# Clears of two slots, block 1's reads and the remaining loads put at other places in the schedule

### What does this kernel compute?

```python
v = (values @ Wv.T).reshape(N, Lv, HEADS, HEAD_DIM)
k = (keys @ Wk.T).reshape(N, Lk, HEADS, HEAD_DIM)
q = (query @ Wq.T).reshape(N, Lq, HEADS, HEAD_DIM)
energy = jnp.einsum('nqhd,nkhd->nhqk', q, k)
attn = jax.nn.softmax(energy / jnp.sqrt(jnp.float32(D)), axis=3)
out = jnp.einsum('nhql,nlhd->nqhd', attn, v).reshape(N, Lq, D)
x = x + _L0_xattn_ref(ctx_1024, ctx_1024, _layernorm(x, axis=-1), ...)
...
```

### What was edited?

POOL's first four clears of slot one move from step -25 to -24 and wait for both of block 0's later q parts. The five clears of slot two move from steps 1 to 5 to steps -7.5 to -3, that of `hid` from 20 to -2. `read_k` of block 1 moves from -6.5 to -4.5, its `read_q` from -5.5 to -4 (the transpose of the first unit's maxima, `max_t`, stands at -5.5). `add_bo` of blocks 0 and 1 moves from -10 and -8.5 to -5 and -4. The second loads move from -21 to -14 and wait for block 0's reads; the six remaining loads move from -5, -4.5, -1, 1, 3, 4 to -1, -0.5, 1, 2, 4, 5.

```diff
@@ -49,12 +49,12 @@
         at.setdefault(round(2 * step), []).append(task)
 
     for piece in range(4):
-        add(-25, "clear", 1, piece)
+        add(-24, "clear", 1, piece)
     add(-20.5, "clear", 0, 4)
     add(-13, "clear", 1, 4)
-    for piece in range(CLEARS):
-        add(1 + piece, "clear", 2, piece)
-    add(20, "clear", SLOTS, 0)
+    for piece, step in enumerate((-7.5, -6.5, -5, -4, -3)):
+        add(step, "clear", 2, piece)
+    add(-2, "clear", SLOTS, 0)
     for k, (layer, b) in enumerate(BLOCKS):
         s = -12.5 if k == 1 else PER_BLOCK * k - 28
         old = k - SLOTS if k >= SLOTS else None
@@ -74,14 +74,14 @@
             add(s + 3.5, "proj_q", k, 0)
             add(s + 3.5, "split_q", k, 0)
             add(s + 4, "write_q" if k >= EXPANDED else "move_q", k, 0)
-            add(s + 4 if k >= EXPANDED else -10, "add_bo", k, 0)
+            add(s + 4 if k > 1 else -5 + k, "add_bo", k, 0)
         v = max(s + 5, free + 1) if k >= EXPANDED else -17
         add(v, "proj_v", k, 0)
         add(v + 1, "proj_v", k, 1)
         if k >= EXPANDED:
-            add(max(s + 6, free), "read_k", k, 0)
+            add(max(s + 6, free) if k > 1 else -4.5, "read_k", k, 0)
             if layer == 0:
-                add(max(s + 7, free), "read_q", k, 0)
+                add(max(s + 7, free) if k > 1 else -4, "read_q", k, 0)
         e = PER_BLOCK * (k + 1)
         add(e + 1, "out_t", k, 0)
         add(e + 1.5, "out_t", k, 1)
@@ -137,8 +137,8 @@
     for u in range(UNITS):
         add(KT * (u + 1) - LEAD / 2, "split_max", u, 0)
         add(KT * (u + 1) - LEAD / 2 + 2.5, "max_t", u, 0)
-    add(-21, "load_second", 0, 0)
-    for n, step in enumerate((-5, -4.5, -1, 1, 3, 4)):
+    add(-14, "load_second", 0, 0)
+    for n, step in enumerate((-1, -0.5, 1, 2, 4, 5)):
         add(step, "load_rest", 0, n)
     add(9, "mask", 0, 0)
     add(10, "mask", 0, 1)
@@ -377,6 +377,7 @@
                 for task in TASKS.get(half, []):
                     kind, k, t = task
                     if kind == "load_second":
+                        sp.wait_ge(kq_read[0], KQ_READ[0])
                         sp.dma_start(proj[:, 4:8, :], projT[:, 4:8, :]).then_inc(proj_in[2], 16)
                         sp.dma_start(rows_sb[:, :, :], rows.partition_broadcast(128)).then_inc(small_in, 16)
                         sp.dma_start(cols_sb[:, :], cols).then_inc(small_in, 16)
@@ -534,6 +535,8 @@
                         if k == SLOTS:
                             nc.gpsimd.memset(hid[:, :, :], 0.0).then_inc(hid_set, 1)
                         else:
+                            if k == 1 and t == 0:
+                                pool.wait_ge(q_split, 2)
                             clear(k, t)
                     elif kind == "split_max":
                         pool.wait_ge(max_taken, 8 * (k + 1))
```

### Where does the old version spend its time?

The page is one execution under the profiler, slowest core; times in us unless marked ns, Lnnn a source line. Parts: engine busy times, 40 slices in busy tenths (PEclk is TensorE's granted clock), DMA queues, the critical chain, the costliest instruction groups (busy, mean ns, idle before and its releaser), DMA issues.

```text
span 348.3 us, 14762 instructions
## 1 busy us (share of the span) xinstructions
PE 278.8 (80%) x6274; PEld 170.7 (49%) x6274; DVE 261.0 (75%) x683; ACT 210.1 (60%) x457; POOL 102.3 (29%) x220
## 2 busy tenths in 40 slices
PE   4109578989899898999998868999999888987432
PEld 2003144546556554756564525756676546644221
DVE  4708858898887888777788797787679987653683
ACT  3003147766767677565676667565655856786443
POOL 6906245501553294235225000055301000100100
PEclk9999969999999999999999999999999999999655
DMA  4631972650162147303330700016110000000000
GB/s 136 147 110 46 217 223 65 182 96 4 39 142 58 48 138 140 98 3 125 64 98 2 183 3 4 20 49 139 37 62 2 5 3 4 18 4 3 0 17 15
DMA packets 20374, 23.96 MB, mean 69 GB/s; under 512 B 2358, under 2 KB 17622, under 8 KB 19542
## 3 DMA queue, kind: packets, MB, share of 16 engines
q1 hardware_dynamic: 19484, 22.31, 24.7%
q10 hardware_dynamic: 826, 0.72, 0.7%
HBM read 13.44 MB, written 9.37 MB: 66 GB/s over the span
## 4 chain that ended last, share of the span: by engine, by line
PE 52%; DVE 16%; ACT 11%; issue 8%; DMA 8%; SPq 1%; POOL 1%; ACTq 1%; DVEq 0%; POOLq 0%
PE st L869 18%; PE sm L869 11%; PE pv L923 10%; PE side L869 10%; ACT probs L575 5%; DVE masked L703 3%; DMA q_scratch<-q_parts 3%; DMA qst<-q_scratch 2%; DVE row_max L700 2%; DMA qst<-max_rows 2%; PE side L1012 1%; DVE q_parts L796 1%; DVE y L831 1%; DVE xq L738 1%; ACT k_f L606 1%
## 5 line engine op out<-in xcount | busy, mean ns | idle before, releaser
L575 ACT ACTIVATE probs<-st 128x512 f32<-128x512 f32 x256 | 138.6, 591 | 10.5 <-PE st L869 10.1
L869 PE MATMUL sm<-kst,qst 128*32 128x512 bf16 x1024 | 105.1, 391 | 23.6 <-DMA qst<-q_scratch 16.1
L869 PE MATMUL st<-qst,kst 128*32 128x256 bf16 x2048 | 105.0, 276 | 11.1 <-ACT probs L575 5.5
L700 DVE TENSOR_REDUCE row_max<-sm 128x1 f32<-128x512 f32 x128 | 83.9, 696 | 32.9 <-PE sm L869 31.2
L703 DVE CUSTOM_DVE_ANT_0 masked<-sm,mask_max 128x512 bf16<-128x512 f32 x128 | 85.9, 687 | 24.8 <-PE sm L869 23.3
L869 PEld LDWEIGHTS st<-qst,kst 128*32 128x32 bf16 x2048 | 56.5, 97 | 56.1 <-ACT probs L575 15.1
L923 PE MATMUL pv<-probs,vst 128*32 128x256 f32 x1024 | 79.6, 381 | 0.3 <-ACT probs L575 0.3
L869 PE MATMUL st<-mask_exp,id 128*32 128x512 bf16 x512 | 52.0, 381 | 6.7 <-ACT probs L575 5.8
L869 PEld LDWEIGHTS sm<-kst,qst 128*32 128x32 bf16 x1024 | 30.1, 97 | 37.4 <-DMA qst<-q_scratch 16.8
L542 POOL CAST max_parts<-row_max 128x8 bf16<-128x8 f32 x32 | 7.0, 218 | 117.4 <-DVE row_max L703 81.3
L923 PEld LDWEIGHTS pv<-probs,vst 128*32 128x32 f32 x1024 | 31.3, 109 | 10.7 <-ACT probs L575 1.9
(11 more groups left out here) (121 smaller groups left out, 343.7 us busy)
## 6 DMA issues: line engine op xcount, KB each, us to landing
kst<-k_scratch SPq DMA_DIRECT2D x14, 384.0 KB, 5.6
k_scratch<-k_parts SPq DMA_DIRECT2D x7, 384.0 KB, 2.6
qst<-q_scratch SPq DMA_DIRECT2D x14, 192.0 KB, 6.0
k_scratch<-k_parts SPq DMA_DIRECT2D x7, 256.0 KB, 2.9
q_scratch<-q_parts SPq DMA_DIRECT2D x7, 192.0 KB, 2.8
k_scratch<-k_parts SPq DMA_DIRECT2D x10, 128.0 KB, 3.0
q_scratch<-q_parts SPq DMA_DIRECT2D x7, 128.0 KB, 2.6
ctx_sb<-ctxT SPq DMA_DIRECT2D x2, 256.0 KB, 2.9
```

The lines of the kernel that those rows point to most:

```text
L575: nc.scalar.activation(probs[step % NP][:, 2 * odd:2 * odd + 2, :], st[half % NST][:, :, :], ACT.Exp, scale=SCALES[layer]).then_inc(exp_do ...
L700: nc.vector.tensor_reduce(m_out, sm[count % 2][:, :], X, ALU.max).then_inc(max_taken, 1)
L869: ins = nc.tensor.matmul(out[c:c + 32], lhsT[:, c:c + 32], rhs, start=start, stop=stop)
```

### What were the times without the change?

| What | before |
|---|---|
| time, median of 3 runs | 351.49 us (351.0 to 351.81) |
| profiled execution, its own time / its span | 350.88 us / 348.3 us |
| busy share PE, DVE, ACT, POOL | 80%, 75%, 60%, 29% |
| first score matmul `sm` starts | 25.93 us |
| first transposed scores `st` start | 45.55 us |
| VectorE's cast f32 to bf16, 128x256, of k (L788) / of q (L796), block 0 | 0.29 us / 4.82 us |
| VectorE's two xq (L738) of block 1 / of block 2, together | 0.59 us / 2.23 us |
| POOL clears a vst (L497) while the latter runs | 57.00 to 58.80 us |

### What happened to the run time?

Change in run time: -2.4%.

| What | before | after |
|---|---|---|
| median, 4 runs each | 351.65 us (351.0 to 353.04) | 342.69 us (341.55 to 344.57) |
| ratio after to before, 95% interval | | 0.9756 [0.9719, 0.9794], 8.6 us |
| profiled execution: its time / its span | 350.88 / 348.3 us | 344.57 / 342.8 us |
| block 0's q cast on VectorE | 4.82 us | 0.29 us |
| first scores `sm` start | 25.93 us | 23.25 us |

The kernel is faster. The profiled execution after is the slowest of the four, so its span is used for stages, not for the size of the gain: it is 7.88 us ahead at 57 us and 5.5 us ahead at the end. One of the four executions of the kernel of experiment five (348.99 us) was in a slower state and is left out of that kernel's ratio.

What follows compares the result with a forecast made beforehand. The prediction took the change to act in the first 60 us, on TensorE's waits for block 0's q and the first maxima. 4.4 + 4.2 + 0.9 + 0.5 - 0.6 = 9.4 us off 351.5 gave 342.1 us, range 339.5 to 345.5.

Steps and rivals of the forecast that it cites:

- the two main mechanisms: At the start: block 0's q cast waits for POOL's clears (4.4 us); TensorE waits for the first maxima's copy (4.2 us).
- The term of the cast: Block 0's second q part on VectorE: with slot one's clears moved behind the split, 4.4 us gained.
- the 0.6 us taken off for later transfers: Second unit's maxima copy follows block 1's reads, and block 2's loads come closer to their use: 0.6 us lost.
- 4.2 us for the wait: TensorE's idle time before the first attention step: the first maxima's copy, issued ahead of block 1's reads, saves 4.2 us.
- 0.9 us for the clock: TensorE's first matmuls after the wait for the first maxima: no longer at half clock, 0.9 us gained.
- the third part's write: Write of block 0's q: meets k's reads instead of the second loads, so its 4.78 us was kept.
- The smaller terms: Block 2's xq on VectorE, 0.5 us gained; the second unit's copy and block 2's loads, 0.6 us lost.
- The xq of block 2: On VectorE, held by the vst clear (2.23 us instead of 0.6): up to 1 us gained, half counted.
- The strongest way to the other side: Late transfers stall steps 4 to 8, slot two's clears delay second maxima: over 9 us lost, about 353 us; slower 0.03.
- Later blocks only shift.: After the first 60 us, where the change acts: later blocks only move in time, with no term of their own.

Runs made afterwards that it cites:

- experiment five: Changed kernel with the second loads alone put back to step -21, without their wait for block 0's reads: 346.42 us, ratio 0.9836.
- experiment one: Kernel before, with block 0's second q part written by a two-input maximum instead of the one-input cast: 350.72 us, ratio 0.9989.

### Why was the prediction right, and where it was not?

The prediction was 342.1 us, range 339.5 to 345.5; measured were 342.69 us. Direction, size and the two main mechanisms held. The term of the cast was too large, and the 0.6 us taken off for later transfers did not show in the trace after. These two errors nearly cancel, so that the number came within 0.6 us is in part luck.

**The main cause.** TensorE no longer waits for the first unit's maxima, the row maxima of four heads that are taken off in the transposed scores. Before, their copy (4 KB) into qst was queued behind 1.15 MB of block 1's reads and took 6.71 us, and TensorE sat idle 4.23 us. With the order of the reads alone put back in the changed kernel, the copy took 7.16 us, TensorE idled 4.75 us, and the kernel took 348.99 us: 5.2 us (uncertain by about 1.7) of the 8.6 us gained. The prediction counted 4.2 us for the wait and 0.9 us for the clock, 5.1 in all.

**The clock.** The prediction counted 0.9 us for TensorE's first matmuls after that wait at half clock (0.50 was granted from 45.5 to 48 us). The granted clock by stages, before, then after, then with slot two's clears alone put back:

```profile
core 0: us, PE busy (x) PEld busy (x) DVE busy (x) ACT busy (x) POOL busy (x), PEclk, DMA share, GB/s
...
42.00:50.00 8.00, 4.45 (x76) 2.68 (x80) 2.87 (x5) 2.96 (x5) 1.66 (x4) 0.57 1.00 276
```

```profile
20.00:24.00 4.00, 0.75 (x8) 0.33 (x12) 0.08 (x1) 0.00 (x0) 0.00 (x0) 0.50 0.08 33
...
36.00:42.00 6.00, 5.26 (x78) 3.37 (x78) 5.11 (x9) 2.85 (x6) 4.91 (x9) 0.72 1.00 203
```

```profile
20.00:24.00 4.00, 1.51 (x16) 0.60 (x20) 0.84 (x2) 0.00 (x0) 0.00 (x0) 1.00 0.17 35
...
36.00:42.00 6.00, 5.35 (x110) 2.67 (x110) 5.83 (x11) 3.47 (x7) 2.02 (x4) 1.00 1.02 176
```

Before, the clock is at 0.57 of full speed on average from 42 to 50 us, the idle wait and what follows it: 0.50 from 45.5 to 48 us, and 0.99 from 49 us on. After, the stretch from 36 to 42 us is at 0.72 although TensorE had no such wait, and the third kernel has 1.00. So the low clock did not go away with the wait in this trace.

What it costs is not settled. From the first transposed scores to block 2's statistics the kernel took 9.19 us before, 9.34 us after and 9.01 us in the third kernel, at the full clock (1.00 from 36 to 49 us); taken alone, this looks as if the low clock were nearly free. But the third kernel ran into another wait there: TensorE waited 0.19 us at 43.41 us for the copy of the second unit's maxima, and VectorE then idled 0.75 us for its next scores. With block 1's reads put back ahead of the first maxima, where TensorE idles and then runs at the low clock until about 49 us (0.50 from 43.5 to 49 us), the same stretch took 10.08 us, 0.74 us more than in the changed kernel and 1.07 more than in the third. That is near the 0.9 us counted, but one trace each, and no run isolates the clock.

The stretch ahead of it gave more than the wait: from the first scores to the first transposed ones the change gives 4.89 us, of which 4.23 are the wait. What gives the rest was not tested.

**The cast and the clears.** The prediction said that VectorE's cast of block 0's q takes 4.82 us because POOL clears a slot at that time, and counted 4.4 us for moving the clears. The mechanism is right: the cast takes 0.29 us after, 4.83 us with the clears alone put back, and 0.42 us as a two-input operation with the memsets running. In the kernel before, the cast, started at 9.74 us, waited through the memsets that followed each other, to 14.56 us. Why the one-input cast waits for them and the two-input operation does not, no row shows.

The size is wrong. With the clears alone put back ahead of the cast, the first scores came 1.55 us later (24.80 against 23.25 us) and the kernel lost 3.0 us (uncertain by about 2.2), not 4.4; even together with the later loads the start gained only 2.7 us. The step that failed is that q's transfers would keep their times. The prediction named the write alone and kept its 4.78 us; but after the change the third part's write is no longer on the chain, and it is the reads behind it that matter, of which the prediction said nothing. The last read of q is issued 4.2 us earlier, nearly the 4.4 counted, but lands after 6.19 us instead of 4.68. Why it takes longer even with the loads gone is open.

**What the prediction left out.** It gave the whole term to the cast. Making the cast free alone in the kernel before, by a two-input operation in its place, gave a ratio of 0.9989 [0.9961, 1.0017], no gain that can be seen: the last read of q then took 9.11 us, with the second loads (585 KB) running beside it. With those loads also behind block 0's reads the ratio was 0.9917 [0.9882, 0.9953], 2.9 us. In the changed kernel with the loads alone put back, the read took 8.49 us and the kernel 346.42 us, a loss of 2.8 us that is no larger than its uncertainty. Over the kernels with late loads and a free cast the read took 5.34 to 6.89 us. So the prediction mentioned the loads only as something that the write no longer meets; in fact their move is what lets the freed cast count. q's reads are issued by ScalarE, the loads by SyncE, and still the last read landed after 8.49 and 9.11 us with the loads beside it against 5.34 to 6.89 without them. What happens between the loads and the reads, no row shows.

**The smaller terms.** The xq of block 2 (its normalized input, two operations with one input on VectorE) takes 0.60 us instead of 2.23; before, and again with slot two's clears alone put back, a memset of 1.80 us on POOL ran at that time. The trace gives it some 0.5 us, as predicted, and with slot two's clears alone put back the timed ratio is the same (0.9757). The 0.6 us were taken off because the copy of the second unit's maxima now follows block 1's reads and block 2's loads come later. In the trace after, no wait for either stands ahead of TensorE's work up to 56 us, and the stretch to block 2's statistics grew by 0.15 us. But the worry had ground: in the three kernels that ran that stretch at the full clock (1.00 from 36 to 49 us; clears of slot two, clears of slot one, or the second loads alone put back) TensorE waited 0.19, 0.28 and 0.46 us for just that copy. The strongest way to the other side, stalls of several us at steps 4 to 8, did not happen.

4.4 was 1.4 to 1.7 us too much. Less the 0.6 us that were taken off, that is the gap between the predicted 9.4 us and the 8.6 us by the ratio.

**"Later blocks only shift."** In the two profiled executions they did not quite: the changed kernel is 7.88 us ahead at 57 us, 7.57 at 81 us, 6.83 at 112 us and 5.5 at the end. But a kernel that differs from the one before by the two-input operation alone does the same: it is 0.44 us ahead at mask_max (64.70 against 65.14 us) and 1.6 us behind at the end (349.9 against 348.3 us). So these 2 us lie within what executions differ by, and nothing ties them to the change. What makes executions differ stays open; the four of the changed kernel lie 3 us apart, and the profiled one is the slowest.

### What carries over to other kernels?

A small copy on which the main engine waits belongs in the queue ahead of a megabyte that is needed later; that order alone was worth 5 us here, for two lines of a schedule. Here a one-input cast on VectorE inside a run of POOL memsets waited through five large ones (4.82 us against 0.29), so clears go behind such a cast, or the cast becomes a two-input operation (0.42 us beside the same memsets). When a stage is freed, look at what the next transfer meets at its new time: the free cast was worth nothing that could be seen until 585 KB of loads had gone out of the way of the reads behind it. And where a stage runs faster in one trace, look for the next wait before calling a slow clock free: here the copy of the second maxima stood in the way in the traces at the full clock.

### What did the runs show of the hardware that was not expected?

- A VectorE cast, started 0.7 us after the first memset of a run on POOL, didn't get in between two of them: it waited 4.8 us, through five large memsets that followed without a gap. Two-input VectorE operations (0.43 us at 9.28 us in the kernel before, 0.42 us at 9.73 in experiment one; 0.42 us at 9.62 in the changed kernel, with no memset on POOL) and the row maxima (seven in 4.73 us, 0.68 us each, from 48.43 us on in the kernel before, with memsets from 48.67 to 52.3; 0.69 us at 46.65 with none) ran beside memsets unharmed.
- The same reads of q, issued at nearly the same time (16.70 to 17.11 us), landed after 5.34, 6.19 and 6.89 us in three kernels with the same work up to there, and after 8.49 and 9.11 us with 585 KB of loads issued from 14.0 and 14.2 us on.
- The granted clock differs between executions with the same work, and at the start of the scores it did not tell how fast matmuls ran: from 20 to 24 us it is 0.50 in the changed kernel and 1.00 with slot two's clears put back, yet the first eight score matmuls took 1.05 and 1.04 us. From 36 to 42 us (0.72 against 1.00) it did: from 38 us on score groups started 0.85 us apart in the one and 0.60 in the other, where VectorE's row maxima set the pace (VectorE was busy 5.83 of those 6 us).
